# Moving VectorE's side pieces ahead of the weighted product in a fused AdaLN attention and mixture-of-experts kernel

## The chip, the cores and the metric

One NeuronCore of a Trainium2 chip. The metric is the device time of one launch in microseconds, as the median of several runs. The profile is of one execution, which has a time of its own.

## The reference, cut to what matters

A transformer block on 8 sequences of 256 tokens of width 128: layer norm with a modulation per sequence, attention with 16 heads, a gated residual, a second modulated layer norm, and a mixture of eight experts with a shared one. Each token takes its two best experts by softmax score plus bias.

```python
x = x + ga * attention(layernorm(x) * (1 + ca) + sa)
h = layernorm(x) * (1 + cb) + sb
scores = softmax(h @ gate_w.T)
idx = top_k(scores + gate_b, 2)[1]
cw = sum(one_hot(idx, 8) * take_along_axis(scores, idx)[..., None], axis=1)
a = swiglu((h @ w1.T + b1) * (h @ w3.T + b3))   # per expert; g = min(., 7), l = clip(., -7, 7)
                                                # g * sigmoid(1.702 g) * (l + 1)
x = x + gb * (sum_e cw[e] * (a[e] @ w2[e].T + b2[e]) + shared(h))
```

## The kernel before, in words

The kernel is written engine by engine, each with its own order of instructions and semaphores between them. Attention runs in the first 184 us. Tokens lie on partitions in 16 tiles of 128 (NT), two to a sequence.

**The expert layers** work on four chunks (c) of 512 tokens, with tokens along the free axis, and in each chunk on nine experts (n), 0 being the shared one. A step is k = 9 c + n, from 0 to 35, and has two half steps: u = 2k for the gate half g, u = 2k + 1 for the linear half l. The last chunk's routing isn't known when the expert layers begin: the residual, the norm, the gate and the top two of its 4 tiles are done beside the first 25 steps. "Late" pieces are these. Buffers of a step are taken in turn from rings of R = 3.

**TensorE** (L1411) does six products of 512 columns per half step (two groups of three, since each fp32 product is split into high and low parts), then, three steps later, the second layer (L1449). A half step u needs the PSUM banks of half step u - 3: it waits for VectorE's P or L of that half step (L1427 to L1430). Its own extra work (transposes, gate products, the last layers of attention) stands behind given half steps; the transposes of the last chunk's expert weights (L1350) stand behind half step 50 and wait for `cw_done`.

**ScalarE** (L742) adds the first biases to both halves (L751, L759) and computes the sigmoid of the step before (L784). Beside that it does the exponential of the late gate (L674, behind half step 41) and the scaling of a chunk's result (L791).

**VectorE** (L1081) does five operations of 128x512 in a step. The prediction calls them P (L1090, from PSUM), M (L1093, the minimum, in place), W (L1138, the weighted product of the step before), L (L1098, from PSUM) and C (L1101, the clip, in place). P, M and W read or write the gate half, L and C the linear half. `beside(u)` puts the side pieces at their half steps:

- L1111, `residual`: L909 and L914, the attention's last residual.
- L1113, `stats2`: two L920, twice.
- L1115, `variances2`: four L950, then L953, L954, L956.
- L1117, `h2_late_lo`: L975, 128x512, the low part of the normed input.
- L1119, `logits_less_max`: L995, L996.
- L1121, `expert_scores`: L1001 to L1004.
- L1123, `top`, twice: L1013 to L1017, the second time behind L1011.
- L1125, `expert_weights`: L1021, L1022.

In these pieces most operations wait for the one before by a semaphore (`link`, L980).

**GpSimd** (L554) does two products of 128x512 in a step: the gate product of the step before (L552), which needs W of that step and the sigmoid, and then the expert product (L543), which needs M of this step and the broadcast expert weights `cwB` (L540), and on which the next step's W waits. Expert 0 has no expert product. In steps 11, 12 and 13 it also does the Newton steps of the late norm (L472 to L478).

**SyncE** issues the broadcasts of the expert weights `cwB` from a scratch in DRAM as their buffers come free (L414), the stores of the results and the writes of the expert weights to the scratch.

Of the kernel before, what the change touches and what calls it, by code (L numbers as in the profile page):

```python
# [25 lines left out]
def block_kernel(nc, x_d, w4_d, cT_d, wmod_d, w13_d, w2_d, b13_d, b2_d, sb2_d, gw_d, gb_d, ident_d, cols_d, rev_d, y_d):  # L26
# [46 lines left out]

    CWT_BY, CWT_OUT_BY = (1, 1, 17, 50), (1, 1, 17, 50)
    OT_BY, DIV_BY, CT_BY, CT_OUT_BY = 3, 3, 10, 10
    OUT_BY, RES_BY, ST2_BY, VARC_BY, NEWTON_BY, XN2_BY = 13, 13, (9, 15), 17, (11, 12, 13), 30
    X2T_BY, H2_BY, H2L_BY, GATE_BY, LOG_BY, GEXP_BY = 33, (35, 36), 38, 39, 39, 41
    SCORE_BY, TOP_BY, WEIGHT_BY = 42, (43, 45), 47
    BACK_AT, FINISH_AT = 4, 5
    OUT_AT, RES_AT, ST2_AT = 15, 15, 1  # L80
    DMA = 16
# [5 lines left out]
    with ctx:  # L87
# [206 lines left out]
        def later(value):  # L294

            return not isinstance(value, int) or value > 0
# [3 lines left out]
        def x_before(c, n):  # L300

            return NE * c + (n - R if n >= R else n - R + 1)
# [500 lines left out]
        def _(dve):  # L803
# [91 lines left out]
            def divided(b, qt):  # L895
                dve.wait_ge(otr_mm, TB * b + qt + 1)
                if later(b):
                    dve.wait_ge(cT_mm, b)
                o = bank[o_bank(b, qt)][:].rearrange("p (h r) -> p h r", h=H)
                dve.reciprocal(rd[:, qt, :], o[:, :, HD]).then_inc(rd_ready, 1)  # L900
                dve.wait_ge(rd_ready, TB * b + qt + 1)
                dve.tensor_tensor(cc[:, qt, :].rearrange("p (h d) -> p h d", h=H), o[:, :, 0:HD],
                                rd[:, qt, :].unsqueeze(2).to_broadcast([P, H, HD]), ALU.mult).then_inc(cc_ready, 1)

            def residual(b):
                dve.wait_ge(o_mm, b + 1)
                if at(b, 0):
                    dve.wait_ge(ga_in, DMA)
                dve.tensor_tensor(rt[:], out_psum(b).rearrange("p (t d) -> p t d", t=TB),  # L909
                                ga_b[:, bass.ds(b, 1), :].to_broadcast([P, TB, D]), ALU.mult)\  # L910
                 .then_inc(rt_ready, 1)
                dve.wait_ge(rt_ready, b + 1)
                xt = xs[:, bass.ds(TB * b, TB), :]
                dve.tensor_tensor(xt, rt[:], xt, ALU.add).then_inc(x2_ready, 1)  # L914

            def stats2(b):
                dve.wait_ge(x2_ready, b + 1)
                for k in range(TB):
                    t = TB * b + k
                    last = dve.bn_stats(st2[:, bass.ds(t, 1), :].rearrange("p a k -> p (a k)"),  # L920
                                      xs[:, bass.ds(t, 1), :].rearrange("p a d -> p (a d)"))
                last.then_inc(st2_done, 1)
# [23 lines left out]
            def variances2(part):  # L946
                T = var_tiles[part]
                dve.wait_ge(st2_done, T.stop // TB)
                for t in range(T.start, T.stop):
                    last = dve.bn_aggr(mv2[:, t, :], st2[:, t, :])  # L950
                last.then_inc(mv2_done, 1)
                dve.wait_ge(mv2_done, part + 1)
                link(dve.tensor_scalar(std2[:, T], mv2[:, T, 1], EPS, None, ALU.add))  # L953
                link(dve.tensor_scalar(std1[:, T].bitcast(mybir.dt.int32), std2[:, T].bitcast(mybir.dt.int32), 1, None,  # L954
                                       ALU.logical_shift_right))
                dve.tensor_scalar(rstd2[:, T].bitcast(mybir.dt.int32), std1[:, T].bitcast(mybir.dt.int32), -1.0, 1597463007.0,  # L956
                                  ALU.mult, ALU.add).then_inc(seed2_done, 1)
# [15 lines left out]
            def h2_late_lo(c):  # L973
                dve.wait_ge(h2_late, 2)
                dve.tensor_tensor(H2l[c], hf2[c % 2], H2h[c].bitcast(fp32), ALU.subtract).then_inc(h2l_late, 1)  # L975
# [15 lines left out]
            def logits_less_max(part, chunks):  # L991
                T = slice(chunks[0] * CT, (chunks[-1] + 1) * CT)
                dve.wait_ge(gate_mm, T.stop)
                logits = bank[GATE_BANK[part]][:, T.start * NE:T.stop * NE].rearrange("p (t n) -> p t n", n=NE)
                link(dve.tensor_reduce(out=r1[0][:, T], in_=logits, axis=AX.X, op=ALU.max))  # L995
                dve.tensor_tensor(lg[:, T], logits, per_token(r1[0], T), ALU.subtract).then_inc(lg_ready, 1)  # L996
# [22 lines left out]
            def expert_weights(part):  # L1019
                T = part_tiles[part]  # L1020
                link(dve.tensor_tensor(eq[:, T], oh[0][:, T], oh[1][:, T], ALU.add))  # L1021
                dve.tensor_tensor(cw[:, T], eq[:, T], lg[:, T], ALU.mult).then_inc(cw_done, 1)  # L1022
# [58 lines left out]
            def chunk(c):  # L1081
                for n in range(NX):
                    r = n % R
                    k = NX * c + n
                    dve.wait_ge(t1g_ready, k + 1)
                    if later(k - R + 1):
                        dve.wait_ge(sg_ready, k - R + 1)
                    if later(x_before(c, n)):
                        dve.wait_ge(x_ready, x_before(c, n))
                    dve.scalar_tensor_tensor(out=pg[r], in0=bank[2 * ((2 * n) % R) + 1][:], scalar=b13[:, n, 2:3],  # L1090
                                           in1=t1g[r], op0=ALU.add, op1=ALU.mult).then_inc(pg_ready, 1)
                    dve.wait_ge(pg_ready, k + 1)
                    dve.tensor_scalar(pg[r], pg[r], LIMIT, None, ALU.min).then_inc(gm_ready, 1)  # L1093
                    if n > 0 or c > 0:
                        weighted(c, n - 1) if n > 0 else weighted(c - 1, NX - 1)
                    beside(2 * k)
                    dve.wait_ge(t1l_ready, k + 1)
                    dve.scalar_tensor_tensor(out=pl[r], in0=bank[2 * ((2 * n + 1) % R) + 1][:], scalar=b13[:, n, 3:4],  # L1098
                                           in1=t1l[r], op0=ALU.add, op1=ALU.mult).then_inc(pl_ready, 1)
                    dve.wait_ge(pl_ready, k + 1)  # L1100
                    dve.tensor_scalar(pl[r], pl[r], -LIMIT, LIMIT, ALU.max, ALU.min).then_inc(lc_ready, 1)  # L1101
                    if n == FINISH_AT and c > 0:
                        finish(c - 1)
                    beside(2 * k + 1)

            def beside(half_step):

                if half_step == DIV_BY:
                    divided(NB - 1, 0)
                    divided(NB - 1, 1)  # L1110
                if half_step == RES_BY:  # L1111
                    residual(NB - 1)
                if half_step in ST2_BY:  # L1113
                    stats2(NB - 2 + ST2_BY.index(half_step))
                if half_step == VARC_BY:  # L1115
                    variances2(2)
                if half_step == H2L_BY:  # L1117
                    h2_late_lo(EARLY)
                if half_step == LOG_BY:  # L1119
                    logits_less_max(1, (EARLY,))  # L1120
                if half_step == SCORE_BY:  # L1121
                    expert_scores(1)
                if half_step in TOP_BY:  # L1123
                    top(1, TOP_BY.index(half_step))
                if half_step == WEIGHT_BY:  # L1125
                    expert_weights(1)

            def weighted(c, n):

                r = n % R  # L1130
                k = NX * c + n
                dve.wait_ge(lc_ready, k + 1)
                if n > 0:
                    dve.wait_ge(x_ready, NE * c + n)
                else:
                    if later(k - R + 1):
                        dve.wait_ge(a_ready, k - R + 1)
                dve.scalar_tensor_tensor(out=X[r], in0=pl[r], scalar=1.0, in1=X[r] if n > 0 else pg[r],  # L1138
                                       op0=ALU.add, op1=ALU.mult).then_inc(yx_ready, 1)

            def finish(c):
                dve.wait_ge(zT_done, c + 1)
                if c > 0:
                    dve.wait_ge(dram_out, DMA * c)
                dve.tensor_tensor(yo, bank[Z_BANK][:].rearrange("p (t d) -> p t d", t=CT),
                                xs[:, c * CT:(c + 1) * CT, :], ALU.add).then_inc(yo_ready, 1)
# [3 lines left out]
            for c in range(NC):  # L1150
                chunk(c)
# [403 lines left out]
```

## Time and profile before

| | |
|---|---|
| median of 3 runs | 339.8 us (339.66 to 340.01) |
| the profiled execution | 339.47 us, of which the span is 337.7 us |
| TensorE, VectorE, ScalarE, GpSimd busy | 91%, 84%, 64%, 61% of the span |
| the expert layers | 184 us to the end |

Times of rows are in microseconds from the start of the span. A row of a timeline is: start, duration, engine, line, operation, output from input, count, and in brackets how long the engine had been idle before it and who ended that. The chain of work that ended last runs through VectorE and TensorE for most of the expert layers, and names GpSimd from 222 to 246 us.

### The profile page before, as it was taken

Reading aid. Unit: us, or ns where it says so; the run is one execution under the profiler, and the core shown is the slowest. Engines: PE = TensorE matmul, PEld = TensorE weight load, DVE = VectorE, ACT = ScalarE, POOL = GpSimd, SP = SyncE. Lnnn points to the kernel's source line nnn. Section 1 sums busy time; section 2 is a strip of 40 time slices with the busy share of each in tenths; the row PEclk is TensorE's granted clock in tenths of the full one; section 3 lists DMA queues with packets and bytes.
Section 4 is the critical chain, followed back from the end, with each engine's and each line's share of the span. In section 5 each row is a group of like instructions: output and inputs, shape, how many; then the busy total and the mean of one; then the engine's idle time right before and its main releaser. Section 6 shows DMA issues by size and latency. Waiting matters only on the chain.

```text
span 337.7 us, 6312 instructions
## 1 busy us (share of the span) xinstructions
PE 307.0 (91%) x1884; PEld 222.8 (66%) x1884; DVE 284.0 (84%) x563; ACT 215.2 (64%) x403; POOL 206.5 (61%) x295
## 2 busy tenths in 40 slices
PE   1786998989999999989999999999999997999983
PEld 1655775867777776766776867766767664776751
DVE  6789787888888888888827799999789999999994
ACT  4635878787878888776765745555475842555451
POOL 2175557474756757478691377648975753766681
PEclk9969999999999999999999999999999997999999
DMA  6820000200000000000000422111223111231110
GB/s 174 292 98 3 5 4 3 66 2 4 4 2 5 2 2 2 1 4 3 3 3 0 105 72 78 34 62 62 62 67 89 44 56 57 58 75 62 67 59 31
DMA packets 9579, 15.39 MB, mean 46 GB/s; under 512 B 3112, under 2 KB 3888, under 8 KB 9424
## 3 DMA queue, kind: packets, MB, share of 16 engines
q1 hardware_dynamic: 9408, 14.80, 14.5%
q8 instruction: 13, 0.21, 0.3%
q10 hardware_dynamic: 144, 0.26, 0.3%
q14 instruction: 14, 0.11, 0.2%
HBM read 13.67 MB, written 1.12 MB: 44 GB/s over the span
## 4 chain that ended last, share of the span: by engine, by line
PE 44%; DVE 29%; issue 11%; POOL 8%; ACT 4%; DMA 1%; SPq 1%; DVEq 0%; ACTq 0%; POOLq 0%
PE bank L1266 8%; PE bank L1238 7%; PE bank L1172 5%; DVE M L886 5%; PE bank L1250 5%; PE bank L1174 5%; PE bank L1173 5%; DVE F L1090 4%; DVE F L1138 4%; DVE F L1098 4%; PE bank L1449 3%; POOL F L543 2%; POOL F L552 2%; DVE F L1101 2%; DVE F L1093 2%
## 5 line engine op out<-in xcount | busy, mean ns | idle before, releaser
L886 DVE TENSOR_REDUCE M<-bank 128x2 f32<-128x512 f32 x128 | 85.8, 683 | 19.9 <-PE bank L1238 19.1
L635 ACT ACTIVATE F<-bank 128x512 f32<-128x512 f32 x128 | 73.6, 598 | 10.5 <-PE bank L1250 8.8
L552 POOL TENSOR_TENSOR F<-F 128x512 f32<-128x512 f32 x35 | 46.2, 1321 | 54.2 <-DVE F L1138 40.7
L1238 PE MATMUL bank<-Kx,Qst 128*128 128x512 f32 x128 | 59.7, 469 | 6.9 <-DVE M L886 6.4
L751 ACT ACTIVATE F<-bank,b 128x512 f32<-128x512 f32 x36 | 24.8, 689 | 53.1 <-PE bank L1174 53.1
L1250 PE MATMUL bank<-Qst,Kx 128*128 128x256 f32 x256 | 51.8, 285 | 0.0
L1250 PEld LDWEIGHTS bank<-Qst,Kx 128*128 128x128 f32 x256 | 46.9, 189 | 5.7 <-ACT F L635 0.6
L543 POOL TENSOR_TENSOR F<-F,cwB 128x512 f32<-128x512 f32 x32 | 47.1, 1471 | 0.4 <-DVE F L1093 0.4
L462 POOL TENSOR_SCALAR Kx<-stage,cols 128x256 fp32r<-128x256 f32 x96 | 45.0, 486 | 0.0
L459 POOL TENSOR_TENSOR Qst<-stage,zcol 128x256 fp32r<-128x256 f32 x24 | 14.7, 611 | 44.5 <-DVE stage L869 44.5
L1449 PE MATMUL bank<-F,w 128*128 128x512 f32 x72 | 38.1, 613 | 2.7 <-POOL F L552 2.5
L1172 PE MATMUL bank<-Kx,w13h 128*128 128x512 f32 x72 | 35.5, 494 | 2.5 <-DVE F L1090 2.5
L1266 PE MATMUL bank<-F,Vb 128*32 128x256 f32 x512 | 34.3, 385 | 2.9 <-ACT F L635 2.9
L1238 PEld LDWEIGHTS bank<-Kx,Qst 128*128 128x128 f32 x128 | 24.8, 194 | 17.2 <-DVE M L886 11.7
L618 ACT ACTIVATE hiS<-bank,cols 128x512 fp32r<-128x512 f32 x32 | 23.4, 732 | 18.1 <-PE bank L1174 15.5
L1172 PE MATMUL bank<-stage,w13h 128*128 128x512 f32 x72 | 33.9, 471 | 0.4 <-DVE F L1090 0.3
L1101 DVE TENSOR_SCALAR F<-F 128x512 f32<-128x512 f32 x36 | 30.8, 855 | 1.2
L759 ACT ACTIVATE F<-bank,b 128x512 f32<-128x512 f32 x36 | 24.7, 686 | 8.0 <-PE bank L1174 6.4
L1090 DVE SCALAR_TENSOR_TENSOR F<-bank,b,F 128x512 f32<-128x512 f32 x36 | 26.7, 741 | 3.0 <-ACT F L751 2.9
L1174 PE MATMUL bank<-Kx,w13h 128*128 128x512 f32 x72 | 28.8, 401 | 0.0
L1138 DVE SCALAR_TENSOR_TENSOR F<-F 128x512 f32<-128x512 f32 x36 | 25.5, 709 | 3.8 <-POOL F L543 3.8
L1173 PE MATMUL bank<-Kx,w13l 128*128 128x512 f32 x72 | 28.5, 397 | 0.0
(147 smaller groups left out, 624.6 us busy)
## 6 DMA issues: line engine op xcount, KB each, us to landing
cwB<-cw_scratch SPq DMA_DIRECT2D x32, 256.0 KB, 3.1
F<-in_w SPq DMA_DIRECT2D x1, 2304.0 KB, 11.3
Qst<-mhl SPq DMA_DIRECT2D x64, 4.0 KB
xs<-in_x SPq DMA_DIRECT2D x3, 256.0 KB, 4.9
out_y<-ga_b SPq DMA_DIRECT2D x3, 256.0 KB, 3.4
w<-in_w SPq DMA_DIRECT2D x1, 576.0 KB, 12.2
ga_b<-ga_scratch SPq DMA_DIRECT2D x1, 512.0 KB, 4.8
xs<-in_x ACTq DMA_DIRECT2D x1, 256.0 KB, 3.9
```

Source lines behind the costliest of these rows:

```text
L462: last = pool.tensor_scalar(Kx[:, par, J * g + j, :], stage[:, 1, g, :].bitcast(fp32), cols[:, 3 + j:4 + j], 0.0, ALU.mult, ALU.add)
L543: pool.tensor_tensor(X[r], pg[r], cwB[:, r, :], ALU.mult).then_inc(x_ready, 1)
L552: pool.tensor_tensor(av[r], X[r], sg[r], ALU.mult).then_inc(a_ready, 1)
L635: act.activation(pt[i % PE_RING], bank[ST_BANK + i % 2][:], ACT.Exp, scale=SCALE)\
L886: dve.tensor_reduce(out=M[:, par, i % 2, 2 * (i // 2):2 * (i // 2) + 2], in_=bank[S_BANK + i % 2][:].rearrange("p (a k) -> p a k", a=2), a ...
L1172: pe.matmul(out, hi, rhi, start=True, stop=False)
L1173: pe.matmul(out, lo, rhi, start=False, stop=False)
L1174: return pe.matmul(out, hi, rlo, start=False, stop=True)
L1238: pe.matmul(bank[S_BANK + i % 2][:], Qst[par][:, g, qt * P:(qt + 1) * P], Kx[:, par, 2 * pair:2 * pair + 2, :].rearrange("p a b -> p (a b) ...
L1250: last = pe.matmul(bank[ST_BANK + h % 2][:, k * S:(k + 1) * S], Kx[:, par, h, k * P:(k + 1) * P], Qst[par][:, h // J, :], start=True, stop ...
L1266: last = pe.matmul(bank[PV_BANK][32 * j:32 * j + 32, (g % 2) * S:(g % 2 + 1) * S], V[par][:, k, h, :], pt[h % PE_RING][:, k * S:(k + 1) * ...
L1449: last = pe.matmul(bank[Y_BANK][:], w2[:, n, :], av[n % R], start=False, stop=n == NX - 1)
```

## The change

The side pieces of half step 2k on VectorE stand ahead of the weighted product W(k-1), no longer behind it. All pieces that stood at odd half steps 9 to 47 (behind C of step k) are put at the even half step that follows: behind M of step k + 1 and ahead of its W. The two that already stood at even ones, `h2_late_lo` at 38 and `expert_scores` at 42, move from behind W to ahead of it. The exponential on ScalarE stays at 41, and the attention's last division at 3 stays where it was. TensorE's, ScalarE's, GpSimd's and SyncE's orders are as before.

```diff
-    OUT_BY, RES_BY, ST2_BY, VARC_BY, NEWTON_BY, XN2_BY = 13, 13, (9, 15), 17, (11, 12, 13), 30
-    X2T_BY, H2_BY, H2L_BY, GATE_BY, LOG_BY, GEXP_BY = 33, (35, 36), 38, 39, 39, 41
-    SCORE_BY, TOP_BY, WEIGHT_BY = 42, (43, 45), 47
+    OUT_BY, RES_BY, ST2_BY, VARC_BY, NEWTON_BY, XN2_BY = 13, 14, (10, 16), 18, (11, 12, 13), 30
+    X2T_BY, H2_BY, H2L_BY, GATE_BY, LOG_BY, GEXP_BY = 33, (35, 36), 38, 39, 40, 41
+    SCORE_BY, TOP_BY, WEIGHT_BY = 42, (44, 46), 48
...
                     dve.wait_ge(pg_ready, k + 1)
                     dve.tensor_scalar(pg[r], pg[r], LIMIT, None, ALU.min).then_inc(gm_ready, 1)
+                    beside(2 * k)
                     if n > 0 or c > 0:
                         weighted(c, n - 1) if n > 0 else weighted(c - 1, NX - 1)
-                    beside(2 * k)
                     dve.wait_ge(t1l_ready, k + 1)
```

## Rows read from the trace of the kernel before

**Rows 1.** The page, busy time of each engine, share of the span, instructions.
```profile
PE 307.0 (91%) x1884; PEld 222.8 (66%) x1884; DVE 284.0 (84%) x563; ACT 215.2 (64%) x403; POOL 206.5 (61%) x295
```
**Rows 2.** Timeline of VectorE, 249 to 285 us.
```profile
249.04 0.74 DVE L1090 SCALAR_TENSOR_TENSOR F<-bank,b,F 128x512 f32<-128x512 f32 x1
...
252.72 0.74 DVE L1090 SCALAR_TENSOR_TENSOR F<-bank,b,F 128x512 f32<-128x512 f32 x1
...
268.30 0.72 DVE L1093 TENSOR_SCALAR F<-F 128x512 f32<-128x512 f32 x1
268.94 0.68 DVE L1138 SCALAR_TENSOR_TENSOR F<-F 128x512 f32<-128x512 f32 x1
269.54 0.17 DVE L1001 TENSOR_REDUCE r<-sc 128x4 f32<-128x32 f32 x1
...
269.96 1.08 DVE L1003 TENSOR_TENSOR lg<-sc,r 128x32 f32<-128x32 f32 x1
271.08 1.21 DVE L1004 TENSOR_TENSOR xn<-lg,gbb 128x32 f32<-128x32 f32 x1
272.32 0.75 DVE L1098 SCALAR_TENSOR_TENSOR F<-bank,b,F 128x512 f32<-128x512 f32 x1
...
277.94 1.28 DVE L1011 SCALAR_TENSOR_TENSOR xn<-hf,xn 128x32 f32<-128x32 f32 x1
...
284.36 0.66 DVE L1021 TENSOR_TENSOR xn<-hf 128x32 f32<-128x32 f32 x1
```
**Rows 3.** VectorE's M and C, all 36 of each: duration in ns min/median/max.
```profile
L1093 DVE TENSOR_SCALAR F<-F x36: 426/502/746, 185.3 to 326.8; 128x512 f32<-128x512 f32 x36
...
L1101 DVE TENSOR_SCALAR F<-F x36: 426/952/970, 186.5 to 328.9; 128x512 f32<-128x512 f32 x36
```
**Rows 4.** Timeline of GpSimd, 269 to 285 us.
```profile
269.70 1.30 POOL L552 TENSOR_TENSOR F<-F 128x512 f32<-128x512 f32 x1 [0.97 <-DVE F L1138]
270.95 1.29 POOL L543 TENSOR_TENSOR F<-F,cwB 128x512 f32<-128x512 f32 x1
...
277.70 1.48 POOL L543 TENSOR_TENSOR F<-F,cwB 128x512 f32<-128x512 f32 x1
...
283.51 1.46 POOL L543 TENSOR_TENSOR F<-F,cwB 128x512 f32<-128x512 f32 x1
```
**Rows 5.** VectorE's groups, shapes apart: busy us and mean ns, idle before.
```profile
L1003 DVE TENSOR_TENSOR lg<-sc,r 128x96 f32<-128x96 f32 x1 | 0.3, 257 | 0.0
...
L953 DVE TENSOR_SCALAR std<-mv 128x8 f32<-128x8 f32 x1 | 0.2, 202 | 0.0
```
**Rows 6.** Timeline of VectorE, 181 to 238 us.
```profile
181.50 0.42 DVE L914 TENSOR_TENSOR xs<-rt,xs 128x256 f32<-128x256 f32 x1
...
211.21 1.05 DVE L914 TENSOR_TENSOR xs<-rt,xs 128x256 f32<-128x256 f32 x1
...
219.74 0.84 DVE L953 TENSOR_SCALAR std<-mv 128x4 f32<-128x4 f32 x1
...
237.33 0.69 DVE L1138 SCALAR_TENSOR_TENSOR F<-F 128x512 f32<-128x512 f32 x1 [1.24 <-POOL F L543]
```
**Rows 7.** Timeline of ScalarE, the table load ahead of the late exponential.
```profile
264.09 1.28 ACT L674 ACT_TABLE_LOAD   x1
```
**Rows 8.** TensorE's timeline, 275 to 287 us; then a stretch with its clock (PEclk, the sixth).
```profile
275.37 0.49 PE L1172 MATMUL bank<-Kx,w13h 128*128 128x512 f32 x1 [0.58 <-DVE F L1090]
...
281.19 0.50 PE L1172 MATMUL bank<-Kx,w13h 128*128 128x512 f32 x1 [1.93 <-DVE F L1090]
...
286.57 0.60 PE L1359 MATMUL bank<-ident,cw 128*8 128x128 f32 x4
...
282.00:284.00 2.00, 2.00 (x6) 1.48 (x5) 1.97 (x4) 0.50 (x2) 1.73 (x2) 0.50 0.00 0
```
**Rows 9.** Timeline of VectorE, P of steps 31 and 32.
```profile
310.93 0.75 DVE L1090 SCALAR_TENSOR_TENSOR F<-bank,b,F 128x512 f32<-128x512 f32 x1 [0.52 <-ACT F L751]
...
315.00 0.75 DVE L1090 SCALAR_TENSOR_TENSOR F<-bank,b,F 128x512 f32<-128x512 f32 x1 [0.60 <-ACT F L751]
```

## The prediction

> **What bounds the kernel now.** I read the busy shares first: TensorE 91%, VectorE 84%, GpSimd 61%, none of them alone the bound [rows 1]. From 184 us on the expert layers run, and I counted in expert steps k = 0 to 35 (chunk k // 9). One step has five VectorE operations: product P(k), minimum M(k), weighted product W(k-1), product L(k), clip C(k). I took them from VectorE's timeline. Between 246.8 us and 309.9 us VectorE never waits for anyone, so this stretch is VectorE's. A plain step, from P(16) to P(17), takes 3.68 us, and from M(21) to W(20) it is 0.64 [rows 2]. TensorE needs about 3.63 for one, so it is nearly as full; it may run only three half steps ahead of VectorE.
>
> Then why does M take 426 ns at best and 746 at worst, C 426 and 970 [rows 3]? GpSimd's timeline answers, and the small routing pieces show it most clearly. L1003 starts at 269.96 and ends at 271.04, L1004 ends at 272.29, L1011 at 279.22, L1021 at 285.02 [rows 2]; GpSimd's products end at 271.00, 272.24, 279.18 and 284.97 [rows 4]. Each ends 0.04 to 0.05 us behind one. The same L1003 on three times the elements took 257 ns with GpSimd idle [rows 5]. So these operations wait for GpSimd to finish; they do not work for 1.1 us. L914 (1.05 against 0.42) and L953 (0.84 against 0.20) are of the same kind [rows 5, 6]. The Trainium skill, SBUF — State Buffer, "Who interferes with whom", has this as a lock on a shared port pair, taken by a VectorE operation with two SBUF inputs or in a 2-port mode. The traces agree.
>
> **What moves.** GpSimd starts its gate product 0.76 us after W starts (268.94 to 269.70), and its expert product right behind [rows 2, 4]; together they are some 2.8 us, in the shadow of which L, C, P and M run. It then waits for the next W. In the new order a piece stands between M and W. M ends 0.28 us behind GpSimd's expert product where it meets it, or starts behind it, so all of the piece meets an idle GpSimd. The price is that M and C lose places where they were sheltered: a piece ahead of P let GpSimd finish before M started. No instruction is added or dropped and no DMA is moved; SyncE's and GpSimd's queues keep their order.
>
> **First half, steps 5 to 9.** The two statistics pieces are as long as before, and M loses its shelter. M took its best 0.43 there, 0.34 of it before W starts; caught behind GpSimd it is 0.65, so +0.31 each [rows 2, 3]. The residual piece: L909 keeps 0.44, L914 goes from 0.98 to 0.36 as in the pair at 181.50 [rows 6], less 0.31 returned by M: -0.31. The variance piece, 1.59 before, becomes 0.94 (L953 at 0.20), and +0.31 for M: -0.34. Sum -0.03; the schedule carried forward gives W(8) at 221.95 for 222.06, -0.1, and I take that. It reaches the stretch from 228 to 246, where GpSimd's Newton steps set the pace (VectorE waits 1.24 us for its product) [rows 6], and passes through it unchanged. With L914 as long as before (0.62 more) the sum would be +0.5, the upper end; the lower end, with M sheltered after all in two of four places, is -0.7.
>
> **Second half, steps 19 to 24, in order of time.**
> L975 ahead of W(18) delays GpSimd by its 0.60; C(19) then waits 0.19 more. Logits (step 20): M(20) +0.32, the piece is unchanged. Scores ahead of W(20): from L1001 to L(21) were 2.78 us (269.54 to 272.32), of which L1003 took 1.12 and L1004 1.24; now four times 0.215 = 0.86, so -1.92. But C(21), which was at its best 0.43 because the scores had outlasted GpSimd, is caught again: +0.52. M(22) with the first top piece behind it: +0.31, the piece itself the same 1.11. M(23): +0.32. Second top piece: 2.44 to 1.34, as L1011 goes from 1.32 to 0.22: -1.10. M(24): GpSimd's product ends at 283.58 and M(24) starts at 283.72, so 0; with the margin gone it would be +0.3. Weights: L1021 and L1022 from 0.80 to 0.33: -0.47.
> Sum for W(23): 0.19 + 0.32 - 1.92 + 0.52 + 0.31 + 0.32 - 1.10 - 0.47 = **-1.83 us**.
>
> By the same section of the Trainium skill's page SBUF — State Buffer the loser of the lock fully blocks, so an M(24) that came 0.15 us sooner would pay to the end of the product, and the sum would be -1.5 instead of -1.8.
>
> **New waits.** Scores need ScalarE's exponential, which stands behind a table load that ends at 265.37 [rows 7]. The logits come at 265.85 instead of 264.2, so the exponential moves by some 0.5 us, to 266.1; the scores start at 269.45. Behind it on ScalarE are the scaling of chunk 1, a bias, sigmoid(20) and the bias for L(21), ready by 270.1 against 270.91: hidden, by 0.8. TensorE's transposes of the last weights stand behind half step 50 and need L1022. Before, L1022 came ahead of P(24) and nobody waited. Now P(24) (283.00) and M(24) stand ahead of it and the weights are there at 284.53. TensorE: half step 47 no longer idles 0.58 us; step 49 no longer waits 1.93 us for P(23) [rows 8], as P(23) ends at 278.1 and TensorE comes there at 278.35. It reaches half step 50 at 280.6, waits about 0.9 for L(23), is through at 282.95, and now **waits about 1.6 us for the weights**. The transposes begin at 284.6 instead of 286.73 (286.57 by the timeline's queued start) [rows 8]: -2.0 to -2.1. Cover gone, this wait is what caps TensorE's gain.
>
> **What sets the end.** Behind step 24 both chains are ahead, VectorE by 1.8 and TensorE by 2.0. At steps 31 and 32 TensorE has a bias product and four transposes more, and VectorE waits for it 0.52 and 0.60 [rows 9]. These 1.12 us are larger than the 0.2 by which VectorE is less ahead, so TensorE's -2.0 is what arrives at the end. With the -0.1 of the first half: **-2.1 us**. Against the profiled execution (339.47 us, span 337.7) that is 337.4; the median of the three runs stands 0.33 above it, so I predict 339.8 - 2.1 = **337.7**.
>
> **Rivals.**
> *The clock falls behind the new wait.* After the 1.93 us idle the granted clock fell to 0.50, 1.2 GHz, for 282 to 284 [rows 8]. Half step 49 took 2.5 us from its start to the second-layer pair instead of 1.4, and the pair 1.6 instead of 0.86: 1.8 us lost. VectorE, then the later of the two, hid it. The new waits (0.9 and 1.6 in 4 us) are as much idle. If it falls before 284.5, it slows half step 50, which waits anyway. If after, half step 51 and its pair lose the same 1.8: TensorE's lead shrinks from 2.0 to 0.2, and the end gains 0.3: 339.5. Against it: the long gap is gone, and the two new ones are broken by 1.4 us of products. 15%. The Trainium skill, TensorE: Matmul & The Clock Gate, "What's actually happening", says that the monitor runs freely and is not tied to the kernel; by that, some executions would show 337.7 and others 339.5.
> *TensorE is freed further.* If the clock stays up and the weights come a little earlier (0.5 us), TensorE leaves with VectorE's lead plus the 1.12 of its late waits as the limit: 1.83 + 1.12 + 0.1 = 3.0, giving 336.8. For it: VectorE would keep 3.68 per step. Against it: P(24) and M(24) stand in front. 10%.
> *The price without the relief: slower.* Should the small operations be slow for another reason (first touch of their operands, the chain of semaphores), they stay slow between M and W, and M has lost its shelter seven times: 7 x 0.31 and 0.71 for C(19) and C(21) are 2.9 us, of which VectorE's late waits for TensorE take up 1.1: +1.8, 341.6. It decides once less than 1.8 of the 4.8 us of relief (0.62, 0.65, 0.90, 1.02, 1.10, 0.47) arrives. Against it stand four ends within 0.05 us of a GpSimd end [rows 2, 4]. 8%.
> *No gain reaches the end*, since TensorE is at 3.63 per step and nearly full. Against it: it idled 2.5 us, and these waits go [rows 8]. 7%, 339.8.
>
> **How the numbers follow.** Forecast 60%, the clock 15%, freed 10%, slower 8%, no gain 7%. The forecast's own range is 336.9 to 338.5, from M(24), L914, the width of the wait for the weights. To leave two in ten out the range goes to 336.5 below and 339.5 above. Some 0.2%, 0.7 us, is what a measurement of this kernel can tell from no change. Faster: forecast, freed and part of the clock case, 0.78. Same: 0.12. Slower: 0.10.
>
> **What the profile after should show.** L1003, L1004, L1011 and L1021 near 0.19 us, L914 under 0.65, L953 near 0.2; M's median up from 502 ns to over 700; more of the Cs at 950; GpSimd idle ahead of the gate products; TensorE's wait for P(23) gone and one for L1022, of 1 to 2 us; the logits piece and statistics unchanged in length. I am wrong if the small operations are still over 1 us, if VectorE waits inside a moved piece, or if TensorE runs at 1.2 GHz behind 284.5 us.

## The result, and the profile after

The changed kernel takes 337.76 us in the median of 8 runs (337.05 to 338.78), the kernel before 339.88 in the median of 8 on the same occasions: 2.1 us less, ratio 0.9935 with a 95% interval of 0.9917 to 0.9954. The prediction was 337.7 and -2.1. The profiled execution of after took 337.2 us, its span is 335.4; that of before had 337.7.

VectorE's timeline, late routing in the kernel after (start, duration):

```profile
268.52 0.72 DVE L1093 TENSOR_SCALAR F<-F 128x512 f32<-128x512 f32 x1
269.16 0.17 DVE L1001 TENSOR_REDUCE r<-sc 128x4 f32<-128x32 f32 x1
...
269.58 0.19 DVE L1003 TENSOR_TENSOR lg<-sc,r 128x32 f32<-128x32 f32 x1
269.81 0.19 DVE L1004 TENSOR_TENSOR xn<-lg,gbb 128x32 f32<-128x32 f32 x1
270.03 0.69 DVE L1138 SCALAR_TENSOR_TENSOR F<-F 128x512 f32<-128x512 f32 x1
...
278.51 0.18 DVE L1011 SCALAR_TENSOR_TENSOR xn<-hf,xn 128x32 f32<-128x32 f32 x1
...
283.80 0.18 DVE L1021 TENSOR_TENSOR xn<-hf 128x32 f32<-128x32 f32 x1
284.02 0.19 DVE L1022 TENSOR_TENSOR cw<-xn,lg 128x32 f32<-128x32 f32 x1
284.13 0.68 DVE L1138 SCALAR_TENSOR_TENSOR F<-F 128x512 f32<-128x512 f32 x1
```

The four operations that took 1.08, 1.21, 1.28 and 0.66 us [rows 2] take 0.18 or 0.19. From L1001 to W(20) it is 0.87 us (269.16 to 270.03; the prediction had 0.86). GpSimd is idle meanwhile, and its product ends ahead of L1001:

```profile
267.50 1.46 POOL L543 TENSOR_TENSOR F<-F,cwB 128x512 f32<-128x512 f32 x1
270.81 1.29 POOL L552 TENSOR_TENSOR F<-F 128x512 f32<-128x512 f32 x1 [1.85 <-DVE F L1138]
```

The price stands in M, and a little in C. All 36 of each, duration in ns min/median/max:

```profile
L1093 DVE TENSOR_SCALAR F<-F x36: 426/722/750, 185.3 to 324.5; 128x512 f32<-128x512 f32 x36
...
L1101 DVE TENSOR_SCALAR F<-F x36: 426/953/969, 186.5 to 326.6; 128x512 f32<-128x512 f32 x36
```

M's median rose from 502 ns [rows 3] to 722; over all 36, M's busy time went from 20.6 to 23.0 us and C's from 30.8 to 31.4, so the price is 3.0 us, mostly M's. L914 took 0.42 us for 1.05 and L953 0.17 for 0.84 [rows 6], as the first half's part of VectorE's timeline shows:

```profile
212.88 0.42 DVE L914 TENSOR_TENSOR xs<-rt,xs 128x256 f32<-128x256 f32 x1
...
221.37 0.17 DVE L953 TENSOR_SCALAR std<-mv 128x4 f32<-128x4 f32 x1
```

On TensorE the waits of 0.58 and 1.93 us for P [rows 8] are gone, and two others have come. Its timeline:

```profile
281.25 0.50 PE L1172 MATMUL bank<-Kx,w13h 128*128 128x512 f32 x1 [0.87 <-DVE F L1098]
...
284.27 0.60 PE L1359 MATMUL bank<-ident,cw 128*8 128x128 f32 x4 [1.36 <-DVE cw L1022]
```

The prediction had about 0.9 and about 1.6. The chain of work that ended last crosses from VectorE to TensorE at just this wait (start, duration, what):

```profile
283.88 0.11 DVE xn L1021
284.02 0.20 DVE cw L1022
284.27 0.60 PE bank L1359 x4
284.87 0.24 PE bank L1172
```

and VectorE, now ahead, waits for TensorE later, as before [rows 9], 0.41 and 0.60 us:

```profile
308.65 0.75 DVE L1090 SCALAR_TENSOR_TENSOR F<-bank,b,F 128x512 f32<-128x512 f32 x1 [0.41 <-ACT F L751]
...
312.71 0.75 DVE L1090 SCALAR_TENSOR_TENSOR F<-bank,b,F 128x512 f32<-128x512 f32 x1 [0.60 <-ACT F L751]
```

The granted clock stayed up over these waits, where before it was 0.50 [rows 8]:

```profile
282.00:284.00 2.00, 0.91 (x4) 0.38 (x3) 1.95 (x5) 0.77 (x2) 1.31 (x1) 1.00 0.03 8
```

**The stretches.** To compare traces whose attention or end differs by chance, I cut each at starts in VectorE's timeline: W(3), W(8), W(14), W(23), the last product L1157, and the end of the span. All in us, each worked out as a difference of two starts; the last two columns are VectorE's waits for TensorE between W(23) and L1157, and the span.

| kernel | W(3) at | W3-W8 | W8-W14 | W14-W23 | W23-L1157 | tail | late waits | span |
|---|---|---|---|---|---|---|---|---|
| before | 201.08 | 20.98 | 24.73 | 39.50 | 44.98 | 6.43 | 1.12 | 337.7 |
| after | 201.01 | 20.85 | 24.65 | 37.62 | 44.84 | 6.43 | 1.01 | 335.4 |
| second half only | 201.16 | 20.97 | 24.54 | 37.65 | 44.81 | 7.57 | 0.97 | 336.7 |
| first half only | 202.35 | 20.85 | 24.62 | 39.48 | 44.21 | 7.19 | 0 | 338.7 |
| cheap pieces back | 201.13 | 20.26 | 24.55 | 37.34 | 44.84 | 6.38 | 1.00 | 334.5 |
| cheap pieces back, again | 201.55 | 20.24 | 24.57 | 37.32 | 44.84 | 7.58 | 1.00 | 336.1 |
| weights' transposes later | 201.13 | 20.85 | 24.63 | 37.61 | 44.24 | 7.24 | 0 | 335.7 |
| combined | 202.91 | 20.25 | 24.58 | 37.32 | 44.24 | 7.50 | 0 | 336.8 |
| combined, again | 202.65 | 20.24 | 24.56 | 37.35 | 44.24 | 7.26 | 0 | 336.3 |
| after, again | 205.18 | 20.85 | 24.64 | 37.63 | 44.81 | 6.39 | 0.97 | 339.5 |
| longer wait | 204.49 | 20.86 | 24.63 | 37.60 | 48.63 | 7.49 | 4.87 | 343.7 |

Where a kernel has two traces, its stretches repeat to 0.03 us; W(3) and the tail do not. From before to after they give -0.07, -0.13, -0.08, -1.88, -0.14 and 0. Small differences in W8-W14 mean less: second half only has before's order there, but 24.54 us for 24.73. One M took 1.56 us for 0.43 in it, and GpSimd's expert product, which starts 0.01 us behind that M, 1.27 for 1.54. In before the two start 0.02 us apart, and it is the product that is longer.

### The profile page after: what moved, and what is told of

Its sections match the earlier page's. It is cut to its first block, busy times and chain, and to the rows that moved or that the text cites. A ratio compares the mean times of both kernels' runs of the same rounds, so it can differ in the third digit from the quotient of the medians.

```text
span 335.4 us, 6309 instructions
## 1 busy us (share of the span) xinstructions
PE 304.9 (91%) x1884; PEld 222.0 (66%) x1884; DVE 281.7 (84%) x563; ACT 215.1 (64%) x403; POOL 206.3 (62%) x295
## 3 DMA queue, kind: packets, MB, share of 16 engines
HBM read 13.67 MB, written 1.12 MB: 44 GB/s over the span
## 4 chain that ended last, share of the span: by engine, by line
PE 55%; DVE 22%; issue 9%; POOL 7%; ACT 4%; DMA 1%; DVEq 0%; ACTq 0%; POOLq 0%
PE bank L1266 8%; PE bank L1172 8%; PE bank L1238 8%; PE bank L1174 7%; PE bank L1173 7%; PE bank L1250 5%; DVE M L886 5%; PE bank L1449 4%; DVE F L1138 3%; DVE F L1090 3%; DVE F L1098 3%; POOL F L543 2%; DVE F L1093 2%; POOL F L552 2%; PE bank L1298 2%
## 5 line engine op out<-in xcount | busy, mean ns | idle before, releaser
L1449 PE MATMUL bank<-F,w 128*128 128x512 f32 x72 | 37.3, 601 | 2.7 <-POOL F L552 2.5
L1172 PE MATMUL bank<-Kx,w13h 128*128 128x512 f32 x72 | 34.4, 477 | 0.9 <-DVE F L1098 0.9
L1172 PE MATMUL bank<-stage,w13h 128*128 128x512 f32 x72 | 33.6, 466 | 0.2 <-DVE F L1098 0.2
L1101 DVE TENSOR_SCALAR F<-F 128x512 f32<-128x512 f32 x36 | 31.4, 873 | 1.2
L1174 PE MATMUL bank<-Kx,w13h 128*128 128x512 f32 x72 | 28.4, 394 | 0.0
L1174 PE MATMUL bank<-stage,w13h 128*128 128x512 f32 x72 | 28.3, 393 | 0.0
```

The costliest lines, as they stand in the source:

```text
L1172: pe.matmul(out, hi, rhi, start=True, stop=False)
L1174: return pe.matmul(out, hi, rlo, start=False, stop=True)
L1449: last = pe.matmul(bank[Y_BANK][:], w2[:, n, :], av[n % R], start=False, stop=n == NX - 1)
```

## The experiments

**1. One half of the change each.** Second half only: residual, statistics and variances stay at their old half steps.

```diff
-    OUT_BY, RES_BY, ST2_BY, VARC_BY, NEWTON_BY, XN2_BY = 13, 14, (10, 16), 18, (11, 12, 13), 30
+    OUT_BY, RES_BY, ST2_BY, VARC_BY, NEWTON_BY, XN2_BY = 13, 13, (9, 15), 17, (11, 12, 13), 30
```

> Only the pieces of steps 19 to 24 (L975, logits, scores, both tops, weights) stand ahead of W; residual, statistics and variances of steps 4 to 8 stay behind C. My theory (relief from GpSimd's products less the shelter of M and C): 2.0 us under the kernel before, so nearly the whole gain; W(23) about 1.8 to 1.9 us earlier against W(14) than before. A theory that all eight moves share the gain evenly gives 1.0 to 1.2 us.

First half only, against before: residual, statistics and variances at after's half steps (that line is left out here), the others stay, and at k >= 18 the side pieces are called behind W.

```diff
+                    if k < 18:
+                        beside(2 * k)
                     if n > 0 or c > 0:
                         weighted(c, n - 1) if n > 0 else weighted(c - 1, NX - 1)
-                    beside(2 * k)
+                    if k >= 18:
+                        beside(2 * k)
```

> Only residual, both statistics and the variances (steps 5 to 9) stand ahead of W, the rest as before. My theory: -0.1 us, since L914 and L953 give back 1.3 us and M gives up its shelter four times (1.25 us). Even sharing gives -0.9 to -1.1 us.

In the stretches both came out as expected: W(14) to W(23) is 37.65 with the second half alone (37.62 with all) and 39.48 without it; the first half gives 0.13 in W(3) to W(8), 20.85 for 20.98. Even sharing is refuted. The medians are less clear. First half: 339.76 against 339.86, ratio 1.0005 (0.9983 to 1.0028), no change, as expected. Second half: 339.01, ratio 0.9979 (0.9955 to 1.0004), less than half of the expected 2.0 us. Its profiled execution tells where the rest may be: the tail is 1.1 us longer than in before. None of its 12 executions has a mean granted clock above 0.983, while four of the 8 of after have 0.987 or 0.988. So where the work was changed, the gain is there; why the clock was lower in all of these executions, the runs don't settle.

**2. An extra operation in either place.** On the kernel before, a sum of two 128x32 tiles is put behind C of steps 15 to 17, or between M and W of steps 16 to 18 (the diff shows the first; the tile and its filling are left out). Each was run once, for its trace.

```diff
+                    if 15 <= k < 18:
+                        link(dve.tensor_tensor(dum[:, 0], dum[:, 0], dum[:, 1], ALU.add))
```

> The kernel before with one more operation, a sum of two 128x32 tiles in SBUF, at the end of steps 15, 16 and 17, behind the clip, each followed by a wait for it. It is there for its time only and changes nothing in the result. Contention theory: each takes about 1.1 to 1.2 us there, ending 0.05 us behind GpSimd's expert product, and gives 0.3 back at the next minimum: W(14) to W(17), 11.03 us before, becomes about 14.0. Rival (small operations are slow by themselves or by their semaphore): it takes as long here as ahead of W.

> The same three operations, but between the minimum and the weighted product of steps 16, 17 and 18. Contention theory: 0.19 us each, 0.22 with its wait, so W(14) to W(17) becomes 11.7 us. Rival: the same as at the end of the step, whatever that is.

Behind C, VectorE's timeline and then GpSimd's:

```profile
253.75 1.28 DVE L1108 TENSOR_TENSOR dum<-dum 128x32 f32<-128x32 f32 x1
255.06 0.75 DVE L1092 SCALAR_TENSOR_TENSOR F<-bank,b,F 128x512 f32<-128x512 f32 x1
255.85 0.43 DVE L1095 TENSOR_SCALAR F<-F 128x512 f32<-128x512 f32 x1
```

```profile
253.50 1.48 POOL L545 TENSOR_TENSOR F<-F,cwB 128x512 f32<-128x512 f32 x1
```

It ends at 255.03 us, 0.05 behind the product's 254.98, and the M behind it is back at 0.43. Ahead of W it takes 0.18:

```profile
255.58 0.18 DVE L1097 TENSOR_TENSOR dum<-dum 128x32 f32<-128x32 f32 x1
```

W(14) to W(17): 14.07 us behind C (expected 14.0), 11.69 ahead of W (11.7), 11.03 without it. The whole price of the place is (14.07 - 11.69) / 3 = 0.79 us for an operation of 0.19.

**3. GpSimd made idle, nothing moved.**

```diff
-                    pool.tensor_tensor(X[r], pg[r], cwB[:, r, :], ALU.mult).then_inc(x_ready, 1)
+                    m = 8 if 20 <= k < 25 else CW
+                    pool.tensor_tensor(X[r][:, 0:m], pg[r][:, 0:m], cwB[:, r, 0:m], ALU.mult).then_inc(x_ready, 1)
```

and the same in the gate product. It too was run once.

> The kernel before, with GpSimd's two products of steps 20 to 24 done on 8 of 512 columns: most of these experts' contribution is left out of the result. Nothing is moved. Contention theory: with GpSimd all but idle, L1003, L1004, L1011 and L1021 take 0.18 to 0.22 us in their old places, minimum and clip of steps 21 to 24 take 0.43 us, and W(19) to W(23), 21.02 us before, shrinks by the relief of 3.5 us and 0.8 us a step, to about 14.5, or to TensorE's 3.63 a step (15 to 15.5) if that comes first. Rival (slow of their own): the four stay over 0.6 us.

In their old places, behind W and C, the four are fast (VectorE's timeline; its lines are numbered two higher here, so L1005 is before's L1003 and L1013 its L1011):

```profile
271.01 0.19 DVE L1005 TENSOR_TENSOR lg<-sc,r 128x32 f32<-128x32 f32 x1
271.24 0.19 DVE L1006 TENSOR_TENSOR xn<-lg,gbb 128x32 f32<-128x32 f32 x1
...
272.25 0.43 DVE L1103 TENSOR_SCALAR F<-F 128x512 f32<-128x512 f32 x1
...
276.56 0.18 DVE L1013 SCALAR_TENSOR_TENSOR xn<-hf,xn 128x32 f32<-128x32 f32 x1
...
281.35 0.18 DVE L1023 TENSOR_TENSOR xn<-hf 128x32 f32<-128x32 f32 x1
```

From M(21) on M and C take 0.43. W(19) to W(23) shrank from 21.02 to 16.20 us; I had expected 14.5 to 15.5 and had counted 0.8 us in each of four steps for M and C. But of the eight there only M(21), C(20), C(22) and C(23) were slow before, and C(20) still meets a full gate product and stays at 0.95. M(21), C(22) and C(23) give back 1.3 us and the small operations 3.5, which is the measured 4.8. That it is GpSimd's work that makes these operations long is shown by this run and by run 2, from either side.

**4. Which pieces should not have moved.** Statistics and logits go back behind C.

```diff
-    OUT_BY, RES_BY, ST2_BY, VARC_BY, NEWTON_BY, XN2_BY = 13, 14, (10, 16), 18, (11, 12, 13), 30
-    X2T_BY, H2_BY, H2L_BY, GATE_BY, LOG_BY, GEXP_BY = 33, (35, 36), 38, 39, 40, 41
+    OUT_BY, RES_BY, ST2_BY, VARC_BY, NEWTON_BY, XN2_BY = 13, 14, (9, 15), 18, (11, 12, 13), 30
+    X2T_BY, H2_BY, H2L_BY, GATE_BY, LOG_BY, GEXP_BY = 33, (35, 36), 38, 39, 39, 41
```

> The kernel after, but both statistics pieces (one SBUF input) go back behind C of steps 4 and 7, and the logits (PSUM input) behind C of step 19: none of them was slowed by GpSimd, and there they shelter M. My theory: M of steps 5, 8 and 20 at 0.43 us, three times 0.3 us back, 0.9 us under the kernel after (some 3.0 under before). If the place of a piece does not matter unless it is itself slowed: as the kernel after, 2.1 under before.

> Statistics and logits behind the clip, once more: 0.9 us under the kernel after if the stretches of the first trace (W(3) to W(8) 20.26 for 20.85, W(14) to W(23) 37.34 for 37.62) reach the end. Rival: the same as after, as its first interval (0.9904 to 0.9968 against 0.9917 to 0.9954) leaves open.

```profile
203.39 0.47 DVE L920 BATCH_NORM_STATS2 st<-xs 128x6 f32<-128x128 f32 x2
203.78 0.73 DVE L1090 SCALAR_TENSOR_TENSOR F<-bank,b,F 128x512 f32<-128x512 f32 x1
204.55 0.43 DVE L1093 TENSOR_SCALAR F<-F 128x512 f32<-128x512 f32 x1
```

```profile
203.15 1.47 POOL L543 TENSOR_TENSOR F<-F,cwB 128x512 f32<-128x512 f32 x1
```

L920 reads one tile and is as long in either place, 0.47 us for the pair, also here beside GpSimd's product. It shelters the M behind it (VectorE's timeline, then GpSimd's). W(3) to W(8) is 20.26 for 20.85, W(14) to W(23) 37.34 for 37.62: 0.87 us less, and 0.91 less in the second trace. Medians: 336.9 us, beside 339.86 for before, ratio 0.9936 (0.9904 to 0.9968); on the second chip 338.16 beside 339.2 for after and 341.45 for before, 0.9909 (0.9876 to 0.9942). The ratio comes from all executions and isn't the quotient of the medians, which would be 0.9913 for the first timing. So the first timing has 0.9 us less than after by the medians and nothing by the ratio; the second has 1.0 by either. The intervals overlap with that of after; the stretches do not.

**5. TensorE's new wait taken away.** The transposes of the last weights and ScalarE's copy stand behind half step 52.

```diff
-    CWT_BY, CWT_OUT_BY = (1, 1, 17, 50), (1, 1, 17, 50)
+    CWT_BY, CWT_OUT_BY = (1, 1, 17, 52), (1, 1, 17, 52)
```

> The kernel after, but TensorE's transposes of the last weights (and ScalarE's copy of them) stand behind half step 52, not 50, so TensorE no longer waits 1.4 us for L1022. My theory: TensorE leaves step 25 about 1 us sooner, VectorE's late waits for it (0.41 and 0.60) shrink, and the time is 0.8 to 1.0 us under the kernel after (2.9 to 3.1 under before); with the idle gone, the granted clock stays up in every execution and the 1.3 us spread of the kernel after (337.1 to 337.8 and 338.6 to 338.8) goes. Rival: the wait was hidden by VectorE's own lateness, and nothing changes (2.1 under before).

TensorE's timeline: no wait for L1022, but one of 0.58 for P(24), which the other had covered.

```profile
283.56 0.50 PE L1172 MATMUL bank<-Kx,w13h 128*128 128x512 f32 x1 [0.58 <-DVE F L1090]
...
287.30 0.60 PE L1359 MATMUL bank<-ident,cw 128*8 128x128 f32 x4
```

VectorE's late waits went from 1.01 to 0, and W(23) to L1157 from 44.84 to 44.24. That 0.60 us, not 1.01, is the gain: with no pause at P(31) and P(32), VectorE meets GpSimd's products again. The total is 337.57 us, 0.9929 (0.9903 to 0.9956), which can't be told from after. In the profiled execution the tail took 0.8 us of it back. There the clock had fallen, while in after it was at 1.00 in the same stretch (the row of this kernel, then that of after):

```profile
330.00:332.00 2.00, 1.25 (x4) 0.29 (x3) 0.00 (x0) 1.02 (x2) 0.00 (x0) 0.50 0.00 0
```

```profile
330.00:332.00 2.00, 1.25 (x5) 0.26 (x4) 0.00 (x0) 1.02 (x2) 0.00 (x0) 1.00 0.00 0
```

The expectation that the clock stays up in every execution was wrong: of its 8 executions four have a mean granted clock of 0.978 to 0.981.

**6. Both edits together**, twice.

> The kernel after with both edits: statistics and logits back behind the clip, and the transposes of the last weights behind half step 52. My theory: the two add, since one shortens VectorE's chain (W(3) to W(8) 20.26, W(14) to W(23) 37.3) and the other the late waits (from the last W(23) to L1157 44.2 instead of 44.8): about 1.5 us under the kernel after at the same clock, some 3.3 to 3.6 under before. Rival: TensorE, at 3.63 us a step, is reached first and one of the two brings nothing.

> Both edits once more. The stretches of its first trace add up to 126.4 us from W(3) to L1157, 128.0 in the kernel after; attention before them and the tail behind them were 1.9 and 1.1 us longer there than in the trace of after, with the clock down at 30 to 40 and at 328 to 332 us. My theory: these are chance, and medians side by side show 1.0 to 1.6 us under after. Rival: with TensorE's idle taken out of step 24, the clock's fall moves to the tail in every execution and takes 1 us back: 0.3 to 0.6 under after.

The stretches add: 20.25, 24.58, 37.32 and 44.24 us, 126.4 from W(3) to L1157, where after has 128.0 and before 130.2. The first timing was 338.55 us beside 340.33 for before, ratio 0.9927 (0.9899 to 0.9955): 1.8 us less by the medians and 2.5 by the ratio, where I had expected 3.3 to 3.6 and after has 2.1 and 2.2; its profiled execution reached W(3) 1.9 us later than that of after, with the clock down in attention:

```profile
32.00:34.00 2.00, 1.65 (x6) 0.94 (x6) 1.96 (x6) 1.99 (x4) 0.75 (x2) 0.50 0.00 0
```

Side by side with after on the second chip it took 337.62 us against 339.2, and 341.45 for before: ratio to before 0.9890 (0.9855 to 0.9925), 1.6 us under after, the upper end of what I expected. The first timing is near the rival's 0.3 to 0.6 or below it, the second well above. In both traces the clock fell in the tail, as the rival has it, while two of the second timing's 9 executions have a mean clock of 0.988 or 0.989, so the fall hardly comes in every one. The rival is not excluded. This kernel has the shortest stretches of the study; how much of its lead reaches the median isn't known better than from 0 to 1.6 us.

**7. After, again, and the wait made longer.** The transposes stand behind half step 49.

```diff
-    CWT_BY, CWT_OUT_BY = (1, 1, 17, 50), (1, 1, 17, 50)
+    CWT_BY, CWT_OUT_BY = (1, 1, 17, 49), (1, 1, 17, 50)
```

> The kernel after once more, beside the next ones on one chip. 2.1 us under before in the medians. Of its executions those whose mean granted clock is 0.987 to 0.988 at 337.0 to 337.8, those at 0.976 to 0.980 at 338.5 to 338.8: same kernel, different places where the clock falls. In the trace W(14) to W(23) at 37.6 us and W(23) to L1157 at 44.8, unless a fall of the clock lies between.

> The kernel after, with TensorE's transposes of the last weights behind half step 49 instead of 50, so that its wait for L1022 grows from 1.4 to some 5.5 us (L1022 itself comes as early as before). My theory: TensorE's -2.0 set the end, so what it loses here arrives whole: its half step 52 comes 2.2 us later, and 1.8 more where the granted clock falls behind so long an idle: 2.2 to 4.0 us over the kernel after. Rival: VectorE's chain sets the end and only the 1.0 us of late waits is TensorE's: 1.2 us over or less.

After took 339.2 us for 341.45, ratio 0.9940 (0.9915 to 0.9965): 2.2 us, the same as at first, on a chip on which both kernels take 1.5 us longer. The tie between clock and time that I had expected of it did not hold well: it has 338.46 and 339.20 at 0.988, and 338.76 at 0.980. With the longer wait, 4.72 us and not the 5.5 expected, the time was 343.6 us, 4.4 over after and 1.0065 of before (1.0035 to 1.0095). TensorE's timeline, then a stretch with its clock:

```profile
287.71 1.01 PE L1359 MATMUL bank<-ident,cw 128*8 128x128 f32 x4 [4.72 <-DVE cw L1022]
```

```profile
288.00:290.00 2.00, 2.00 (x7) 1.02 (x5) 1.86 (x3) 0.00 (x0) 1.66 (x2) 0.50 0.74 226
```

W(23) to L1157 grew from 44.81 to 48.63 us, by 3.8. It is as predicted for a wait with a fall of the clock behind it (4.0), and the rival's 1.2 is refuted: at this place TensorE sets the end. Elsewhere the two traces differ only where nothing was changed, by -0.7 us up to W(3) and +1.1 in the tail.

## Why the prediction was right, and where not

**Operations that wait for GpSimd: right.** Runs 2 and 3 show the cause, and the ends within 0.05 us of GpSimd's were the right sign. The slower rival, price without relief, fell with them. The Trainium skill, SBUF — State Buffer, "Who interferes with whom", has only operations with two SBUF inputs or in a 2-port mode contend with GpSimd. The traces agree: the two-input operations waited (1.08 us for 0.19), and so did M and C (0.72 and 0.95 us for 0.43), one-input operations of the `tensor_scalar` form that the page counts among those with 2-port modes (no run shows the mode itself); L920, with one input, took 0.47 us for two beside a product as without one.

**First half, -0.1: right.** Measured -0.13 in W(3) to W(8), and run 1 gives it alone. M's lost shelter, four times 0.31, ate up the relief of L914 and L953, as the working had it. Run 4 shows that half of that price had bought nothing.

**Second half, -1.83: right.** Measured -1.88 in W(14) to W(23). M(24) was sheltered (0.43), so the +0.3 that hung on a margin of 0.14 us did not come.

**TensorE's new waits: right in place, one a little short.** 0.87 for 0.9 and 1.36 for 1.6. The transposes start 2.30 us sooner (286.57 to 284.27), of which 0.28 had come by W(14): 2.02 for the 2.0 to 2.1 predicted. Runs 5 and 7 show that this wait capped the gain and that TensorE set the end of after.

**The clock: one step was wrong.** I wrote that the 1.8 us lost at half speed in before were hidden by VectorE. They were hidden only until P(31) and P(32). In two traces with the old order at this place, first half only and the extra operation ahead of W, TensorE idled 1.91 us there as well, but the clock did not fall: the late waits were 0 and W(23) to L1157 took 44.2 us. First half only, TensorE's timeline and a stretch with its clock:

```profile
282.17 0.50 PE L1175 MATMUL bank<-Kx,w13h 128*128 128x512 f32 x1 [1.91 <-DVE F L1090]
...
284.00:286.00 2.00, 2.00 (x8) 1.13 (x6) 2.00 (x3) 0.56 (x1) 1.98 (x2) 1.00 0.00 0
```

With the fall it took 44.98 in before and 44.97 in the run with the operation behind C. So the 1.12 us of late waits in before were the fall's price, 0.77 us net, and not TensorE's extra work of chunk 3 as such. In after the same waits, 1.01 us, are the price of the wait for L1022. The one replaced the other, and the sum came out as if neither had changed. Against a before without that fall the gain at this point is 0.8 us less.

The same fall is in the step that the -2.1 rests on, TensorE's -2.0. From W(14) the transposes start 39.78 us later in before, 38.49 in first half only and 37.76 in after: of TensorE's 2.02 us, 1.29 were the fall's and 0.73 came from the new order. The two traces of run 2, less the 3.04 and 0.66 us that their operations add, agree: 39.75 with the fall and 38.51 without. From W(14) to L1157 after gains 2.02 us on before and 1.23 on the trace without the fall. (The fall costs 1.6 us and not 1.8: from the first product of half step 49 to the last of half step 50 it is 5.14 us with it and 3.52 without.) I took the trace with the fall as what before is, without asking how often it comes; that the median also moved by 2.1 is in that part luck. In how many executions of before the clock falls there is not recorded. The mean granted clocks give an estimate: beside runs 1, 4 and 5 the three executions of before at 0.988 took 338.6 to 338.7 us and the nine at 0.983 had a median of 339.6; in the first timing of after its four at 0.987 or 0.988 took 337.1 to 337.8. Between executions of the same mean clock the gain would be some 1.4 us.

**The clock rival: right that it varies, wrong about where.** The two profiled executions of after show no fall behind the new wait. In its second trace, and in those of two other kernels, the clock fell in attention at 30 to 40 us, and in many traces it fell in the tail. The tail is 6.4 us where the clock stayed up until near its end, and 7.2 to 7.6 in the traces where it fell sooner. The Trainium skill, TensorE: Matmul & The Clock Gate, "What's actually happening", has the monitor run freely and not start with the kernel. The traces agree: 1.9 us idle had a fall behind it in the two that reached W(3) at 201.1 us, and none in the two that reached it at 202.3 to 202.4.

**Freed further, 336.8: not reached by this change**, since the weights came as late as computed. With the wait removed by hand it brought 0.6 us, not 0.9.

## What to carry to other kernels

Before moving a small operation, look whether it ends just behind an operation of GpSimd: then its length is the wait, and it belongs where GpSimd is waiting for VectorE. An operation that isn't slowed is better left in front of one that is, which it shelters. Then follow what the moved result releases; here TensorE's transposes wait for the last weights, which come 1.1 us later against W(23) than before, and that capped the gain. And cut traces at fixed operations: stretches repeated to 0.03 us where executions of one kernel on one chip differed by up to 3.7 us. Last, ask of a wait in the trace whether a fall of the clock stands behind it, and whether another execution has it: the estimate of a gain changes with the answer.

## What I had not expected of the hardware

Four kernels with the same order of work around half step 49 and the same 1.90 to 1.93 us of idle TensorE had, behind it, a fall of the granted clock to 0.50 in two traces and none in the other two. The tail was 0.8 to 1.1 us longer in traces in which the clock fell early in it, as much as some of the edits save. The time to W(3), before anything that the change touches, ran from 201.0 to 205.2 us over the traces; a fall at 30 to 40 us goes with three of the late ones (202.91, 204.49, 205.18), and for the others, such as 202.35 in the first half's run, the cause stays open.
